# Moving a mixture loss behind a base product, and splitting the composed weight by halves

## The edit

It does three things. `base_aside(6, 1)` and the first half of the first held tile stand ahead of the loss matmul in TensorE's program, the latter behind a wait for `st_ad` 10. The identity matmuls that add x to the held tiles move from the last loop to the held products. And the composed weight is made one half (`oh`) after the other instead of both interleaved over `kc`, with a semaphore count for each half on the way through ScalarE and VectorE.

```diff
             t.wait_ge(res_ad, 32)
+            base_aside(6, 1, pb[5])
+            def held(i, oh):
+                lt = HELD[i]
+                base(lt, oh, pb[2 * i + oh], False)
+                t.matmul(pb[2 * i + oh][:, 0:512], identb_s[:],
+                         xr[:, lt * 1024 + oh * 512:lt * 1024 + oh * 512 + 512],
+                         start=False, stop=False)
+            t.wait_ge(st_ad, 10)
+            held(0, 0)
             t.wait_ge(l_ch, 4)
             t.matmul(pb[6][:, 0:8], onesf_s[:], lsum[:, 0:8], start=True,
                      stop=True).then_inc(loss_mm, 1)
-            base_aside(6, 1, pb[5])
-            for i, n_st in ((0, 10), (1, 12)):
-                t.wait_ge(st_ad, n_st)
-                for oh in range(2):
-                    base(HELD[i], oh, pb[2 * i + oh], False)
+            held(0, 1)
+            t.wait_ge(st_ad, 12)
+            held(1, 0)
+            held(1, 1)
...
-            for kc in range(C):
-                if kc % 2 == 0:
-                    t.wait_ge(d_wct[kc // 2], 16)
-                for oh in range(2):
+            for oh in range(2):
+                for kc in range(C):
+                    if kc % 2 == 0:
+                        t.wait_ge(d_wct[kc // 2], 16)
                     mm = t.matmul(pb[6 + oh][0:65, 0:512], ...)
-            mm.then_inc(m_mm, 1)
+                mm.then_inc(m_mm, 1)
...
-                    if i == 0 and oh == 0:
-                        t.wait_ge(m_ev, 1)
-                        t.wait_ge(mb_ad, 1)
+                    if i == 0:
+                        t.wait_ge(m_ev, oh + 1)
+                        t.wait_ge(mb_ad, oh + 1)
...
-            a.wait_ge(m_mm, 1)
-            a.activation(... pb[6] ...)
-            a.activation(... pb[7] ...).then_inc(m_ev, 1)
+            for oh in range(2):
+                a.wait_ge(m_mm, oh + 1)
+                a.activation(... pb[6 + oh] ...).then_inc(m_ev, 1)
...
-            v.wait_ge(m_mm, 1)
             v.wait_ge(v_cb, 1)
-            v.tensor_add(... pb[6][64:65, 0:512], bb[:, 0:512])
-            v.tensor_add(... pb[7][64:65, 0:512], bb[:, 512:1024]).then_inc(mb_ad, 1)
+            for oh in range(2):
+                v.wait_ge(m_mm, oh + 1)
+                v.tensor_add(... pb[6 + oh][64:65, 0:512], ...).then_inc(mb_ad, 1)
```

More of the change, by code:

```diff
@@ L540, in _ @@
             t.wait_ge(st_ad, 14)
-            for oh in range(2):
-                base(HELD[2], oh, pb[4 + oh], False)
+            held(2, 0)
+            held(2, 1)
             t.wait_ge(d_wu, 16)
             t.wait_ge(h_ev, 4)
-            for kc in range(C):
-                if kc % 2 == 0:
-                    t.wait_ge(d_wct[kc // 2], 16)
-                for oh in range(2):
+            for oh in range(2):
+                for kc in range(C):
+                    if kc % 2 == 0:
+                        t.wait_ge(d_wct[kc // 2], 16)
                     mm = t.matmul(pb[6 + oh][0:65, 0:512],
@@ L559, in _ @@
                     bank = pb[2 * (i % 4) + oh]
-                    if lt >= NST:
-                        if lt not in HELD:
-                            base(lt, oh, bank, False)
+                    if lt >= NST and lt not in HELD:
+                        base(lt, oh, bank, False)
                         t.matmul(bank[:, 0:512], identb_s[:],
@@ L651, in _ @@
                              scale=1.0).then_inc(h_ev, 1)
-            a.wait_ge(m_mm, 1)
[L653 to L656, removed]
+            for oh in range(2):
+                a.wait_ge(m_mm, oh + 1)
+                a.activation(w3[0:64, W3_MSEL + oh * 512:W3_MSEL + oh * 512 + 512],
+                             pb[6 + oh][0:64, 0:512], AF.Identity, bias=0.0,
+                             scale=1.0).then_inc(m_ev, 1)
             for s in range(LT + 1):
@@ L886, in _ @@
             v.tensor_add(bb, bb, w3[64:65, W3_CB:W3_CB + 1024]).then_inc(v_cb, 1)
-            v.wait_ge(m_mm, 1)
             v.wait_ge(v_cb, 1)
[L889 to L892, removed]
+            for oh in range(2):
+                v.wait_ge(m_mm, oh + 1)
+                v.tensor_add(w3[64:65, W3_MSEL + oh * 512:W3_MSEL + oh * 512 + 512],
+                             pb[6 + oh][64:65, 0:512],
+                             bb[:, oh * 512:oh * 512 + 512]).then_inc(mb_ad, 1)
             z_done = 0
```

## The program it belongs to

```python
# x: [8, 2048, 1024], after attention, residual and layer norm
base = einsum('btd,od->bto', x, base_W) + base_b
m1, m2 = x.mean(axis=1), (x * x).mean(axis=1)
inv_var = 1 / disc_sigma**2
losses = (m2 @ inv_var.T - 2 * m1 @ (disc_mu * inv_var).T + const) / D
idx = argmin(losses, axis=expert)          # one expert for each sequence
h = relu(x @ down_W[idx] + down_b[idx])    # 64 wide
a = h @ up_W[idx] + up_b[idx]
y = a @ conv_W[idx].T + conv_b[idx]
out = layernorm(x + base + y)
```

## Baseline

| | us |
|---|---|
| median of 3 runs | 434.95 |
| the runs | 432.04, 434.95, 435.23 |
| the profiled execution, its time | 433.22 |
| its span, slowest core (all: 429.3 to 431.4) | 431.4 |
| TensorE busy | 384.2 (89%) |
| VectorE busy | 224.3 (52%) |
| ScalarE busy | 194.6 (45%) |
| chain that ended last | TensorE 70%, VectorE 11%, DMA 7%, issue 6%, ScalarE 3% |

### Profiler output for the unedited kernel

One profiled execution on the slowest core, in us unless ns is written; L12 is line 12 of the kernel. 1 busy time (PEld: TensorE's weight loads), 2 busy tenths in 40 slices (PEclk: granted clock), 3 DMA queues, 4 the chain that ended last, 5 costly groups with the idle time before them and its releaser, 6 DMA issues.

```text
span 431.4 us, 6658 instructions; the slowest of 8 cores (429.3 to 431.4 us)
## 1 busy us (share of the span) xinstructions
PE 384.2 (89%) x2121; PEld 181.8 (42%) x2121; DVE 224.3 (52%) x453; ACT 194.6 (45%) x351; POOL 61.5 (14%) x72
## 2 busy tenths in 40 slices
PE   0599999979999989999999999988899859979880
PEld 0155555535444454544444444433444424424330
DVE  0046888760100076332245666776788881057884
ACT  1045555531111133358747677676623300136775
POOL 8400000010000002014422222333300006000000
PEclk9999999989999999999999999999999989968996
DMA  7999999999920000000000000000000006904444
GB/s 92 162 167 172 160 165 181 167 166 166 174 40 1 2 0 8 1 2 0 2 1 2 2 2 2 0 2 1 1 2 2 1 0 87 155 16 189 190 194 194
DMA packets 9426, 30.91 MB, mean 72 GB/s; under 512 B 1425, under 2 KB 2065, under 8 KB 8498
## 3 DMA queue, kind: packets, MB, share of 16 engines
q0 software_dynamic: 6368, 21.90, 32.3%
q1 hardware_dynamic: 3026, 8.61, 5.1%
HBM read 44.01 MB, written 8.39 MB: 121 GB/s over the span
## 4 chain that ended last, share of the span: by engine, by line
PE 70%; DVE 11%; DMA 7%; issue 6%; ACT 3%; POOL 2%; DVEq 0%; ACTq 0%; POOLq 0%
PE pb L348 13%; PE pb L429 13%; PE pb L320 13%; PE pb L453 11%; PE pb L408 4%; DMA w<-convb,expidx 3%; DMA w<-wk 3%; PE pb L496 2%; DVE lnst L917 2%; PE pb L334 2%; DVE lnst L918 2%; PE pb L441 2%; PE pb L484 2%; PE pb L336 2%; PE pb L509 2%
## 5 line engine op out<-in xcount | busy, mean ns | idle before, releaser
L320 PE MATMUL pb<-xt,w 128*128 128x512 bf16 x256 | 64.9, 396 | 15.8 <-DMA xt<-xT 13.8
L408 PE MATMUL pb<-w,xt 128*128 128x512 bf16 x256 | 62.3, 392 | 2.6 <-ACT yt L666 1.8
L453 PE MATMUL pb<-gt,ekr 128*128 128x512 bf16 x256 | 60.5, 379 | 2.0 <-DVE yt L789 2.0
L429 PE MATMUL pb<-xt,w 128*128 128x512 bf16 x256 | 60.5, 380 | 0.0
L348 PE MATMUL pb<-ekr,xr 128*128 128x512 bf16 x256 | 57.6, 387 | 0.9 <-ACT ekr L589 0.9
L967 POOL TENSOR_TENSOR ekr<-ekr,kring 128x512 bf16<-128x512 bf16 x32 | 36.9, 1152 | 108.8 <-ACT kring L628 108.8
L584 ACT ACTIVATE kring<-pb,smallsb 128x512 bf16<-128x512 f32 x32 | 22.0, 688 | 51.2 <-PE pb L320 51.2
L320 PEld LDWEIGHTS pb<-xt,w 128*128 128x128 bf16 x256 | 24.0, 100 | 42.6 <-issue 21.8
L803 DVE TENSOR_REDUCE mx<-pb 128x8 f32<-128x512 f32 x32 | 22.0, 688 | 37.6 <-PE pb L441 37.6
L408 PEld LDWEIGHTS pb<-w,xt 128*128 128x128 bf16 x256 | 25.2, 101 | 36.0 <-issue 9.4
L348 PEld LDWEIGHTS pb<-ekr,xr 128*128 128x128 bf16 x256 | 25.3, 100 | 31.8 <-issue 3.3
(11 more groups left out here) (136 smaller groups left out, 463.1 us busy)
## 6 DMA issues: line engine op xcount, KB each, us to landing
out<-yt SPq DMA_DIRECT2D x16, 512.0 KB, 2.7
xr<-xtok POOLq DMA_DIRECT2D x4, 1024.0 KB, 53.2
xt<-xT POOLq DMA_DIRECT2D x3, 1024.0 KB, 32.4
w<-wk POOLq DMA_DIRECT2D x8, 256.0 KB, 16.9
w<-wv POOLq DMA_DIRECT2D x1, 2048.0 KB, 73.8
w<-wo POOLq DMA_DIRECT2D x1, 2048.0 KB, 86.8
w<-wq POOLq DMA_DIRECT2D x1, 2048.0 KB, 99.0
w<-wbase POOLq DMA_DIRECT2D x1, 2048.0 KB, 31.8
```

The lines of the kernel that those rows point to most:

```text
L320: mm = t.matmul(pb[i % 2][:, 0:512], w1[:, c * 1024 + kc * 128:c * 1024 + kc * 128 + 128], xt[:, ltb * 4096 + kc * 512:ltb * 4096 + kc * 5 ...
L408: mm = t.matmul(bank[:, 0:512], x2t(lt, kc), w1[:, wb:wb + 512], start=(kc == 0), stop=(alone and kc == C - 1))
L429: mm = t.matmul(pb[n % 2][:, 0:512], w2[:, wb:wb + 128], xt[:, xb:xb + 512], start=(kc == 0), stop=(kc == C - 1))
L453: mm = t.matmul(pb[5 + half][:, 0:512], phi((lt // 4) * 8 + c)[:, (lt % 4) * 128: (lt % 4) * 128 + 128], gt[:, c * 1024 + half * 512:c * 1 ...
```

## On the chip

Change in run time: +0.68%.

The changed kernel is 0.7% slower: ratio to the kernel before 1.0068 (95% interval 1.0042 to 1.0094), which is about 3.0 us of 434.83 us. The medians of 20 runs each are 437.00 us and 434.83 us, 2.2 us apart.

The account below looks back on a forecast made before the run. One chain, from loss terms through gathers to VectorE's layer norms, was taken to set the end, not TensorE. Loss +2.3 to +4 us, end -0.8 to +0.4, likeliest +3.4, gave 438.3 us, range 435.3 to 441.0.

Parts of the forecast that it names:

- base product (6, 1) fills idle time and is free: TensorE ahead of the loss matmul: a base product fills 4.54 us of idle time, at no cost.
- the loss is 2.3 to 3.5 us later, up to 4: Loss matmul behind nine held matmuls: starts at 355.6 to 356.8 instead of 353.31, and the gathers move with it.
- The price of the half clock: Nine matmuls ahead of the loss: 2.99 us at a granted clock of 0.50, against 1.9 us at full clock.
- the half clock comes back after a shorter idle of some 3 us: TensorE ahead of the held product: about 3 us of idle is left, so the half clock is expected again.
- making the composed weight by halves saves 0.8 us at the far end: Bias to first output tile: first statistics some 0.8 us earlier; ten matmuls behind the last conv piece take most back.
- the likeliest +3.4: Whole kernel: likeliest sum of +2.3 to +4 us for the loss and -0.8 to +0.4 us at the end.
- the identity matmuls leave a stretch in which TensorE does not limit: Identity matmuls moved by the change: they leave a stretch where TensorE is not the limit; no size given.

## Review

### Why the prediction was right

The main cause is the place of the loss matmul. The change put nine matmuls of a held tile ahead of it, behind a wait that is fulfilled only after the loss terms are ready. The loss, the argmin and all gathers wait for them, and the gathers set when the last loop can start. With the loss alone put back ahead of those nine, the ratio to the kernel before fell from 1.0068 to 0.9997 (0.9982 to 1.0011); with eight of these matmuls moved alone, in the kernel before, it was 1.0085 (1.0070 to 1.0099).

- That base product (6, 1) fills idle time and is free: nothing spoke against it. In the three kernels with the loss back ahead of the held half, this product still stood ahead of the loss, and the loss started 0.31 us behind its terms on every core.
- That the loss is 2.3 to 3.5 us later, up to 4: measured 2.57 us on three cores, 4.0 on two and 4.4 on three, the last over the forecast. The price of the half clock was too low: nine matmuls were put at 2.99 us, from a window whose nine matmuls include the two of the loss, only eight columns wide (0.56 us together). Nine of 512 columns took 3.80 us on core 0 of the changed kernel. On the two cores with 4.0 us the clock had risen again before the ninth.
- That the half clock comes back after a shorter idle of some 3 us: right for five cores of eight and wrong for three, in one execution, after the same 3.4 us of idle time. The metric is the slowest core, so the five decide. With 14 useless matmuls in the gap the loss came 2.88 us behind its terms on every core and the ratio was 1.0034 (1.0016 to 1.0053): of 3.0 us about 1.5 us, (1.0068 - 1.0034) x 434.83, is clock, the rest order; the intervals leave that division rough.
- That making the composed weight by halves saves 0.8 us at the far end, most of it lost again at the half clock: the saving was too large. It was read from the slowest core, whose first products of the last loop ran at the half clock. The mean from convb's use to the first statistics fell from 4.02 to 3.50 us with the loss on time, and to 3.77 us in the changed kernel, where VectorE had to wait 0.4 to 0.8 us for the second half of the weight on four of the eight cores.
- Not foreseen: VectorE takes up the loss 0.5 us sooner (0.46 us instead of 1.00 in the mean), because the two additions that it used to be in are done by then, and convb's gather was 0.6 us shorter in the mean (13.76 instead of 14.31 us), for a reason that no run shows. Some 1 us given back here against a delay of 4.4 us where 2.3 to 3.5 was the price: that the total came out at 3.0 us, close to the likeliest +3.4, is in part luck. The order, the wait and the chain behind it were right by more than luck, as the runs with the loss put back and with the eight matmuls moved alone show.
- The weak step was that the identity matmuls leave a stretch in which TensorE does not limit, so that their move is harmless. Without them TensorE stands idle for longer ahead of the fifth tile (3.05 us against 2.17 on most cores), the first half of that tile's base product runs at the half clock for longer, and VectorE waits for it: up to 2.37 us in the changed kernel, at most 1.15 us before. With the loss ahead and these matmuls back in the last loop the ratio was 0.9970 (0.9951 to 0.9989), against 0.9997 (0.9982 to 1.0011) without them there. In those two traces the first statistics to the end took 48.09 and 48.94 us, 48.53 before: what was won behind convb was given back a few tiles later.

### What to carry to other kernels

Before work is moved into an idle gap of an in-order engine, look at what each piece waits for: a piece whose wait is fulfilled later than that of the instruction it overtakes delays that instruction by the wait and by its own length. The base product was ready and cost nothing; the held half was released by VectorE after the loss terms, and the gathers paid for it. On a short chain count TensorE's work at the half clock where it has just been idle for some 3 us, as it was here on five cores of eight, and with several cores take the slowest one's clock. And matmuls that could be done earlier can be worth more where they stand, between two waits, than out of the way, as the identity matmuls were.

### What the runs showed of the hardware

The granted clock differed between cores in one execution, after the same idle time: in the changed kernel, with 3.45 us of idle ahead, core 0 ran the nine matmuls at 0.50 (1.2 GHz, 0.43 us each) and core 2, with 3.44 us, at 1.00 (2.4 GHz, 1.89 us for eight). The Trainium skill, page "TensorE: Matmul & The Clock Gate", section "What's actually happening", says that the number of slow matmuls varies from run to run of one kernel. No kernel was traced twice here, so no trace shows that; core 0's mean granted clock, 0.959 to 0.980 over 19 runs of the changed kernel, agrees with it, and the trace shows that it varies from core to core.

A second surprise: the gathers' own time, from the issue of convb's gather to its use, was 12.4 to 15.0 us over the cores and executions that were read, with the same bytes moved. That spread is as large as most steps of the far end, and its cause stays open.
